# One program for both parts of a transformer block: no barrier between them, and the weights prepared inside the first batches

**Trace summary.** The page is one execution under the profiler, slowest core; times in us unless marked ns, Lnnn a source line. Parts: engine busy times, 40 slices in busy tenths (PEclk is TensorE's granted clock), DMA queues, the critical chain, the costliest instruction groups (busy, mean ns, idle before and its releaser), DMA issues.

```text
span 2676.9 us, 54775 instructions
## 1 busy us (share of the span) xinstructions
PE 2504.6 (94%) x16880; PEld 1513.1 (57%) x16880; DVE 2188.6 (82%) x4294; ACT 1725.0 (64%) x4759; POOL 1097.7 (41%) x907
## 2 busy tenths in 40 slices
PE   0899999999999999995799999999999999999995
PEld 0455555555555555552466666666666666666663
DVE  6877777777777777763599999999999999999995
ACT  2656666655666665553486777767777676777763
POOL 0334444444444444442144443444434444344442
PEclk9999999999999999997899999999999999999997
DMA  5222222222222222211411111111111111111110
GB/s 192 64 86 73 92 73 94 94 94 94 71 93 74 91 94 94 94 66 61 169 40 64 48 47 47 47 63 47 47 47 47 55 47 55 47 47 47 48 55 16
DMA packets 54258, 188.90 MB, mean 71 GB/s; under 512 B 6208, under 2 KB 7616, under 8 KB 54208
## 3 DMA queue, kind: packets, MB, share of 16 engines
q1 hardware_dynamic: 54208, 188.28, 20.4%
HBM read 121.11 MB, written 67.14 MB: 70 GB/s over the span
## 4 chain that ended last, share of the span: by engine, by line
PE 40%; DVE 5%; issue 5%; ACT 1%; POOL 1%; DMA 1%; DVEq 0%; ACTq 0%; POOLq 0%; SPq 0%
PE ba L1823 6%; PE bk L1862 4%; PE bt L1802 4%; PE bt L1813 3%; PE bk L1779 2%; PE bk L1781 2%; PE bk L1780 2%; PE bq L1765 2%; PE ba L1844 2%; PE bu L1844 2%; PE bq L1767 2%; PE bq L1766 2%; PE ba L1850 1%; DVE kneg L1505 1%; PE ba L1878 1%
## 5 line engine op out<-in xcount | busy, mean ns | idle before, releaser
L515 ACT ACTIVATE prob<-prob,negmax 128x128 f32<-128x128 f32 x1024 | 396.1, 389 | 230.4 <-DVE negmax L636 230.3
L463 POOL TENSOR_TENSOR prob<-prob,rsum 128x512 f32<-128x512 f32 x256 | 318.2, 1262 | 501.8 <-DVE rsum L640 501.8
L1227 POOL TENSOR_TENSOR qe<-qe,qinv 128x512 f32<-128x512 f32 x256 | 279.5, 1097 | 437.9 <-DVE qinv L1499 437.8
L1299 ACT COPY kext<-bt 128x512 f32<-128x512 f32 x256 | 151.3, 591 | 181.7 <-PE bt L1813 177.6
L523 ACT COPY probt<-scores 128x512 f32<-128x512 f32 x256 | 147.5, 590 | 184.7 <-PE scores L930 184.6
L1823 PE MATMUL ba<-kext,cxt 128*128 128x512 f32 x512 | 252.4, 595 | 0.0
L1862 PE MATMUL bk<-gm,qet 128*128 128x128 f32 x2048 | 239.2, 275 | 0.7 <-ACT qet L1310 0.7
L1862 PEld LDWEIGHTS bk<-gm,qet 128*128 128x128 f32 x2048 | 236.2, 192 | 5.4 <-ACT qet L1310 0.9
L1310 ACT COPY qet<-bt 128x512 f32<-128x512 f32 x256 | 148.7, 581 | 108.1 <-PE bt L1802 105.3
L1304 ACT ACTIVATE qe<-qe,x_scale_q 128x512 f32<-128x512 f32 x256 | 182.0, 723 | 52.0 <-DVE qe L1488 49.7
L1480 DVE TENSOR_REDUCE qmax<-bq 128x8 f32<-128x512 f32 x256 | 172.5, 684 | 31.6 <-PE bq L1767 30.7
(11 more groups left out here) (210 smaller groups left out, 6374.6 us busy)
## 6 DMA issues: line engine op xcount, KB each, us to landing
cx_dram<-cx_out SPq DMA_DIRECT2D x32, 513.0 KB, 6.6
cx_all<-cx_dram SPq DMA_DIRECT2D x32, 513.0 KB, 3.5
xa<-x SPq DMA_DIRECT2D x32, 512.0 KB, 3.8
cx_in<-ctx SPq DMA_DIRECT2D x32, 512.0 KB, 4.5
xres<-x SPq DMA_DIRECT2D x32, 512.0 KB, 4.5
x_dram<-x SPq DMA_DIRECT2D x32, 512.0 KB, 2.9
xn_dram<-xn_all SPq DMA_DIRECT2D x32, 512.0 KB, 2.9
x_xn<-xn_dram SPq DMA_DIRECT2D x32, 512.0 KB, 4.6
```

Of the source, the lines that this page charges most:

```text
L463: nc.gpsimd.tensor_tensor(prob[:, k], prob[:, k], rsum[:, k].unsqueeze(2).to_broadcast([P, NG, P]), ALU.mult).then_inc(s_norm, 1)
L515: last = nc.scalar.activation(prob[:, k, g, :], prob[:, k, g, :], ACT.Exp, bias=negmax[:, k, g:g + 1], accum_out=psums[:, k, g:g + 1])
L1227: nc.gpsimd.tensor_tensor(e, e, qinv[:, r, :].unsqueeze(2).to_broadcast([P, XH, XD]), ALU.mult).then_inc(S["q_norm"], 1)
```

**Timings so far.**

| what | value |
|---|---|
| median of 3 runs | 2678.09 us (2676.61 to 2682.95) |
| the profiled execution, its own time | 2678.79 us |
| its span in the profile | 2676.9 us |
| granted clock of TensorE, mean | 0.985 of full speed |
| busy TensorE (matmuls) | 2504.6 us, 94% |
| busy VectorE | 2188.6 us, 82% |
| busy ScalarE | 1725.0 us, 64% |
| busy GpSimd | 1097.7 us, 41% |

**Task.**

```python
x = x + attention(layernorm(x), Wq, Wk, Wv, Wo)          # 32 heads of 32, 8 for keys and values, rotary, causal
x = x + linear_attention(layernorm(x), ctx, ctx, ...)    # 8 heads of 64 over channels: softmax(k) over the row,
                                                         # context = k v^T, out = context^T softmax(q), Wo, norm, gain
x = x + ffn(layernorm(x), w_gate, w_up, w_down, ...)     # activations rounded to 8-bit codes, silu(gate) * up
```

**Patch.** The three blocks become one. The five functions of the first part are now called at the head of the second part's block, and its last two turns (`run(batches + 1)`, `run(batches + 2)`) are no longer turns of a loop but single steps, put between the steps that the second part's turn -1 had for batch 0.

- The weights are loaded into the tile in which their halves will lie: chunk k lands where the halves of chunk k + 2 go. x's first load stands ahead of them, and its norm among the maxima. The first projection takes the eight chunks as they come.
- The maxima of the output weights are replaced by their sums of magnitudes, on ScalarE in turn 0; their high and low parts are made in turn 1.
- The tiles of the second part that batch 0 needs first (`cx_all`, `kexp`, `xn_all`, `qe` and others) are views of the projection weights, which are dead after the last projection; other tiles are views of `prob` and `probt`.

The core of the diff, without the changes of indentation:

```diff
+    wqkv = shared["wqkv"]
+    wqkv_hi, wqkv_lo = wqkv[:, 0:KC, 0:NQKV], wqkv[:, 0:KC, NQKV:2 * NQKV]
+    in_qkv = [wqkv[:, k + 2, :].bitcast(FP32) for k in range(KC)]
+    in_o = [wo[:, k + 2, :].bitcast(FP32) for k in range(KC)]
...
-            run(-1, True, False, False, False, False)
-            if weights:
-                weights()
+        begin()
             run(0, True, True, False, False, False)
...
             run(batches - 1, False, True, True, True, True)
+        if early:
+            early()
             run(batches, False, False, True, True, True)
-            run(batches + 1, False, False, False, True, True)
-            run(batches + 2, False, False, False, False, True)
...
+        def begin():                                        # SyncE
+            load_x(0)
+            for dst, src in ((id32[:, :], d["ident"]), (swq, d["xwq_t"]), (swk, d["xwk_t"]),
...
+            for k in range(KC):
+                sp.dma_start(in_qkv[k], d["wqkv_t"][k * P:(k + 1) * P, :]).then_inc(s_w[k], 16)
+            load_ctx(0)
...
+        def early():
+            sp.wait_ge(s_kv, batches)
+            sp.wait_ge(s_cst, 16 * (batches - 1))
+            sp.dma_start(shared["cx_all"], cx_dram[0, :, :]).then_inc(loaded["cx_loaded"], 16)
+            sp.wait_ge(s_x2st, 16)
+            sp.dma_start(shared["xn_all"], xn2_dram[0, :, :]).then_inc(loaded["xn_loaded"], 16)
...
+        def output_bound(k):                                # ScalarE, turn 0
+            act.wait_ge(s_wo_in, 16 * KC)
+            nc.scalar.activation(spill[:, k, :], in_o[k], ACT.Abs, accum_out=chunk_max[:, 1, k:k + 1]).then_inc(s_osum, 1)
+        def output_high(k):                                 # ScalarE, turn 1
...
+            nc.scalar.activation(wo_hi[:, k, :], in_o[k], ACT.Identity, scale=wup[:, 1:2]).then_inc(s_wohi, 1)
...
+        def begin():                                        # VectorE
+            ln_statistics(0)
+            ln_moments(0)
...
+            power(0)
+            ctx_max(0)
             for k in range(KC):
+                dve.wait_ge(s_whi, k + 1)
+                nc.vector.scalar_tensor_tensor(wqkv_lo[:, k, :], in_qkv[k], wup[:, 0:1], wqkv_hi[:, k, :],
+                                               ALU.mult, ALU.subtract).then_inc(s_wlo, 1)
...
+        def begin():                                        # TensorE
...
+            for k in range(KC):
+                pe.wait_ge(s_wlo, k + 1)
+                for a, w in ((xnt_hi, wqkv_hi), (xnt_hi, wqkv_lo), (xnt_lo, wqkv_hi)):
+                    first, end = k == 0 and a is xnt_hi and w is wqkv_hi, k == KC - 1 and a is xnt_lo
+                    q0 = nc.tensor.matmul(acc[0][:, :], a[:, k, :], w[:, k, 0:BANK], start=first, stop=end)
+                    q1 = nc.tensor.matmul(acc[1][:, :], a[:, k, :], w[:, k, BANK:E], start=first, stop=end)
+                    kv = nc.tensor.matmul(scores[:, 0, :], a[:, k, :], w[:, k, E:NQKV], start=first, stop=end)
...
+        def attention_done(eng):
+            eng.wait_ge(s_x2lo, batches)
         def walk(eng, run, weights=None, ready=None):
             run(-1, True, True, False, False, False)
+            if eng is not nc.tensor:
+                attention_done(eng)
...
+            attend, output_projection = late["tensor"]      # TensorE, ahead of the second part's walk
+            pe.wait_ge(s_pte, 8 * batches)
+            key_project(0, 0, True)
+            attend(batches - 1, 0)
+            attend(batches - 1, 1)
+            pe.wait_ge(s_qka, 2 * batches)
+            context_transpose(0, 0, True)
+            output_projection(batches - 1, 0, False)
+            key_project(0, 1, True)
+            output_projection(batches - 1, 1, False)
+            pe.wait_ge(s_x1, 2 * batches)
+            query_project(0, 0, True)
+            key_project(0, 2, True)
+            query_project(0, 1, True)
+            context_transpose(0, 1, True)
+            key_project(0, 3, True)
             walk(pe, run)
```

More of the change, by code:

```diff
@@ L54, in cross_tensors @@
     return {
+        "keep": ctx,
+        "wqkv": sb("wqkv", [P, KC + 2, 2 * NQKV], FP16),
+        "prob": sb("prob", [P, 8, NG, P]),
+        "probt": sb("probt", [P, 8, NG * P]),
+        "x1": sb("x1", [P, E]),
+        "xn2_all": sb("xn2_all", [P, 2 * E], FP16),
         "id32": sb("x_id32", [P, P]),
@@ new lines, in phase_attention @@
+    xa = sb("xa", [P, E])
+    xn = sb("xn", [P, E])
+    xres = sb("xres", [P, E])
+    cx = sb("cx_in", [P, E])
+    cx_all = sb("cx_out", [P, CXW], FP16)
+    cdown = cx_all[:, 2 * E:2 * E + 2].bitcast(FP32)
+    kscale = cx_all[:, 2 * E + 2:CXW].bitcast(FP32)
+    cmax = sb("cmax", [P, 1])
+    call = sb("cmax_all", [P, 1])
+    cpow = sb("cpow", [P, 1])
+    cup = sb("cup", [P, 1])
+    x1 = shared["x1"]
+    stats = sb("stats", [P, 2, 6])
+    moments = sb("moments", [P, 2])
+    rstd = sb("rstd", [P, 1])
@@ new lines, in phase_attention @@
+    xn2 = sb("xn2", [P, E])
+    xn2_all = shared["xn2_all"]
+    stats2 = sb("stats2", [P, 2, 6])
+    mom2 = sb("mom2", [P, 2])
+    rstd2 = sb("rstd2", [P, 1])
+    at_hi = sb("at_hi", [P, KC, P], FP16)
+    at_lo = sb("at_lo", [P, KC, P], FP16)
+    pctx = ExitStack()
+    ctx.enter_context(pctx)
+    scores = pctx.enter_context(nc.psum_tensor("scores", [P, NJ, BANK], FP32))
+    acc = [pctx.enter_context(nc.psum_tensor(f"acc{n}", [P, BANK], FP32)) for n in range(4)]
+    s_xw = sem("x_weights")
@@ new lines, in phase_attention @@
+    s_vec = sem("x_vectors")
+    s_xmax = sem("wq_partition_max")
+    s_xspread = sem("wq_max_spread")
+    s_xpow = sem("wq_power_ready")
+    s_xwhi = sem("wq_high")
+    s_u = sem("u_full")
+    s_utaken = sem("u_taken")
+    s_w = [sem(f"weights_loaded{k}") for k in range(KC)]
+    s_wo_in = sem("output_weights_loaded")
+    s_tab = sem("tables_loaded")
+    s_chunk = sem("chunk_max_ready")
+    s_wmax = sem("partition_max")
+    s_wspread = sem("max_spread")
+    s_pow = sem("power_ready")
@@ new lines, in phase_attention @@
+    s_whi = sem("high_parts")
+    s_wlo = sem("low_parts")
+    s_osum = sem("output_weights_summed")
+    s_vord = sem("vector_order")
+    s_const = sem("half_ready")
+    s_wohi = sem("output_weights_high")
+    s_wolo = sem("output_weights_low")
+    s_xa = sem("x_loaded")
+    s_xres = sem("residual_loaded")
+    s_store = sem("x1_stored")
+    s_ord = sem("ln_order")
+    s_var = sem("variance_ready")
+    s_rstd = sem("rstd_ready")
+    s_ln = sem("rstd_scaled")
+    s_passed = sem("vector_passed")
@@ new lines, in phase_attention @@
+    s_passed_sp = sem("sync_passed")
+    s_xn = sem("xn_ready")
+    s_xhi = sem("xnt_high")
+    s_xlo = sem("xnt_low")
+    s_xnt = sem("xnt_full")
+    s_q = sem("q_full")
+    s_kv = sem("kv_full")
+    s_ropq = sem("q_rotated_halves")
+    s_ropk = sem("k_rotated_halves")
+    s_vnext = sem("v_next_ready")
+    s_v = sem("v_ready")
+    s_roped = sem("roped_ready")
+    s_qkt = sem("qkt_full")
+    s_qka = sem("qkt_out_scalar")
+    s_qkd = sem("qkt_out_vector")
+    s_s = sem("scores_full")
@@ new lines, in phase_attention @@
+    s_masked = sem("scores_taken")
+    s_max = sem("max_ready")
+    s_exp = sem("exp_done")
+    s_rsum = sem("rsum_ready")
+    s_norm = sem("prob_ready")
+    s_pt = sem("probt_full")
+    s_pte = sem("probt_ready")
+    s_av = sem("av_full")
+    s_ahi = sem("av_high")
+    s_alo = sem("av_low")
+    s_wo = sem("wo_full")
+    s_x1 = sem("x1_ready")
+    s_cx = sem("ctx_loaded")
+    s_spread = sem("ctx_max_spread")
+    s_cmax = sem("ctx_max")
+    s_call = sem("ctx_max_all")
+    s_cpow = sem("ctx_power")
@@ new lines, in phase_attention, with walk @@
+    s_cdown = sem("ctx_down")
+    s_cup = sem("ctx_up")
+    s_chi = sem("ctx_high")
+    s_clo = sem("ctx_low")
+    s_cst = sem("ctx_stored")
+    s_ord2 = sem("ln2_order")
+    s_var2 = sem("variance2_ready")
+    s_rstd2 = sem("rstd2_ready")
+    s_ln2 = sem("rstd2_scaled")
+    s_xn2 = sem("xn2_ready")
+    s_x2hi = sem("xn2_high")
+    s_x2lo = sem("xn2_low")
+    s_x2st = sem("xn2_stored")
+    loaded = shared["loaded"] = {n: sem("x_" + n) for n in ("cx_loaded", "xn_loaded")}
+    def walk(eng, run, begin, early=None):
+        begin()
+        run(0, True, True, False, False, False)
+        run(1, True, True, True, False, False)
+        run(2, True, True, True, True, False)
+        with eng.Fori(3, batches - 1) as i:
+            run(i, True, True, True, True, True)
+        run(batches - 1, False, True, True, True, True)
+        if early:
+            early()
+        run(batches, False, False, True, True, True)
@@ new lines, in attention_gpsimd, with rope_sum, normalise, rstd2_pow @@
+    def attention_gpsimd(pool):
+        nc.gpsimd.memset(minus_half[:, :], -0.5).then_inc(s_const, 1)
+        nc.gpsimd.memset(shared["minus_half"][:, :], -0.5)
+        nc.gpsimd.memset(shared["ones"][:, :], 1.0)
+        nc.gpsimd.memset(shared["magic"][:, :], MAGIC)
+        pool.wait_ge(s_const, 1)
```

(240 more changed lines are left out.)

1559 lines of the change are left out of this document (684 added, 875 removed).

**Estimate beforehand.** The prediction took TensorE as busy nearly throughout the steady loops, with gains only where it starves: 2678 - 25 (start) - 32 (between the parts) = 2621 us, between 2600 and 2640 us.

**Effect.** The edit saved 1.8% of the run time.

The changed kernel takes 2632.63 us (median of 4 runs, 2632.16 to 2634.35) against 2680.52 us for the kernel before (median of 4 runs as well): a ratio of 0.9822, with a 95% interval of 0.9806 to 0.9838, or 47.9 us. The prediction was 2621 us between 2600 and 2640 us.

The account below looks back on a forecast made before the run.

Parts of the forecast that it names:

- The first projection would start near 34 us and end near 51 us, 41 us earlier: At the start: projection begins with the first low part near 34 us and ends near 51 us instead of 92.
- Of these 41 us, 25 us would be kept: At the start: part of the 41 us goes back to work moved into the first turns; 25 us stay.
- rotations of queries and keys with TensorE idle: At the start: VectorE's rotations run with TensorE idle and take back part of the 41 us; no size of its own.
- sums of the output weights ahead of batch 1's norm: At the start: ScalarE's sums stand ahead of batch 1's norm and take back part of the 41 us; no own size.
- the low parts of the output weights inside batch 1's turn: At the start: VectorE makes eight output low parts, twice 4.87 us, inside batch 1's turn, taking back part of the gain.
- The passage would give 32 us: Between the two parts: batch 0's keys fit into TensorE's idle time before the last norm, so 32 us go.
- The last norm was expected near 1261 us in the old count: Between the parts: last norm done near 1261 us, where batch 0 proper had begun at 1293.72 us.
- The loops might pay 1 us a turn: Steady loops: moved tiles or new work order might cost each of 58 turns 1 us, then 2679 us in total.

Follow-up runs that it names:

- a run whose total moved by 0.9 us: Changed kernel without any work on the output weights, a constant set by GpSimd in their place, against the changed kernel: 2631.76 us.

**Why the prediction held, and where it missed.**

**The main cause.** The kernel became 47.9 us faster (45.9 us between the two profiled executions) since TensorE starved less in two places that the loops don't touch. About two thirds, 31.4 us, come from the passage between the two parts (from the last steady store of x1 to the first output), and 15.4 us from the start. In the passage TensorE idled for 22.9 us instead of 48.5 us, and it took 126.2 us instead of 132.0 us for the same matmuls, at a mean granted clock of 0.93 instead of 0.86. Three parts of the passage's change were undone one after the other. The median rose by 12.7 us when the keys and queries of the second part's first batch, batch 0, no longer ran in the drain (the last batches of the first part). It rose by 9.4 us more when their loads waited for the last store, and by 10.6 us more when the queries came after the keys, behind a load in SyncE's queue. With the start's gain that is the time before again, to within the last run's spread of 5.6 us. The barrier itself was worth nothing measurable: with it the first key projection came 6.33 us after the last store was issued, and with a plain wait for the landed stores 6.35 us.

**The first projection would start near 34 us and end near 51 us, 41 us earlier.** Right: it starts at 35.57 us, its last matmul starts at 52.56 us, and it ends 40 us earlier.

**Of these 41 us, 25 us would be kept.** This is the step that failed: 15.4 us were kept. The prediction named three things that take the time back: rotations of queries and keys with TensorE idle, sums of the output weights ahead of batch 1's norm, and the low parts of the output weights inside batch 1's turn. It allowed 16 us for them together, and from the first projection to the first store of x1 24.6 us were taken back. With all work on the output weights left out and a load of the same size kept, this stretch was 16.9 us shorter (91.9 us instead of 108.8 us), and the first store of x1 came 16.6 us earlier; with only the sums moved into a gap of ScalarE it came 5.8 us earlier. So the output weights' preparation alone cost as much as I had allowed for everything, and 7.7 us remain for the rest. That these are the rotations and a pipeline with one batch in it was not shown by a run of its own; without the work on the output weights TensorE still waited 5.4 us for rotations, against 1.0 us in the kernel before.

The only one of these terms with a figure was the eight low parts, at their busy time (9.7 us); the rest had no working. The waits after point to what was missing, though no run separates them: ScalarE's and VectorE's steps alternate, a low part waits up to 2.87 us for a high part that stands between the exponentials of a batch, and what follows it on VectorE, the rotations above all, waits too; TensorE waited 8.9 us for rotated queries and keys. TensorE then paid twice: from the end of the first projection to the first store of x1 it idled for 17.4 us instead of 2.6 us, and it took 74.8 us instead of 64.6 us for nearly the same matmuls, at a mean granted clock of 0.83 instead of 1.00. That these matmuls would run at a lower clock was no term of the prediction.

In the timeline after, matmuls of 512 columns follow one another at 0.43 us when the first projection starts (35.94, 36.37, 36.80 us) and at 0.215 us at its end, the levels of 1.2 and 2.4 GHz. The Trainium skill, "TensorE: Matmul & The Clock Gate", section "Back-to-back issue gap", gives for an isolated matmul a spacing of the columns over 1.2 GHz at the lower level, and of the columns over 2.4 GHz plus 2.5 ns at the higher; the trace agrees (0.43 and 0.215 us).

**The passage would give 32 us.** Right: 31.4 us. The last norm was expected near 1261 us in the old count; its store is issued at 1244.67 us, which with the 15.4 us of the start is 1260.1 us. The keys did fit into the drain, at a price: it is 2.7 us longer. So the mechanism was right and not only the sum. But the prediction took the old chain as a whole without asking which of its links was worth what: with keys and queries put behind the last norm again only 12.7 us were lost, as the early loads and the queries between the keys save the rest by themselves. As the passage is two thirds of the gain, the total stayed in the range although the start kept 9.6 us less than forecast.

**The loops might pay 1 us a turn.** They didn't: 1041.9 us for the first part's loop before and after, and 0.3 us more in all over the second part's loop.

**What stays open.** In both kernels that left out the work on the output weights the passage took 4.0 to 4.2 us more and the second part's loop 2.8 to 3.0 us more (42.16 us a turn instead of 42.06 us). In the passage it is TensorE's busy time that grew, to 131 us from 126.2 us, at a mean granted clock of 0.89 instead of 0.93; why the clock was lower, and what the loop lost at a clock of 1.00, no run shows.

**What to carry to other kernels.**

At the seam between two stages, list what the second stage's first turn waits for, link by link: here the overlap with the drain, an early load, and a load that stood behind another in its queue were worth 9 to 13 us each by the medians, and the barrier nothing that could be measured. When setup work is moved from ahead of the loop into its first turns, price it as links of a chain between engines, not by its busy time. And cut two traces at events that both have before explaining a total: a run whose total moved by 0.9 us had gained 17.7 us in one stretch, from the first store of the split context to the first store of x1, and lost 9.9 us ahead of it and 7 us behind it. And read the busy time of TensorE and its granted clock beside each stretch: the same 774 to 776 matmuls of the passage took between 126 and 138 us.

**What the runs showed of the hardware.**

A VectorE tensor_scalar of 128x1024 that takes 0.81 us took 11.56 us beside a row of eight GpSimd writes of 1.81 us each. It was not done between two of the writes, but ended 0.5 us after the last one. So its wait was as long as what was left of the row, and not of one write.

In the passage, 774 to 776 matmul records kept TensorE busy for 126.2 us at a mean granted clock of 0.93, for 131.3 us at 0.89, for 132.0 us at 0.86 and for 138.1 us at 0.83, in four kernels. The mean counts idle time too and is no strict measure: with keys, queries and loads behind the drain it was 128.9 us at 0.89.
